# An LSTM cell by a three-element scan, with tanh of i, f, o before that of g, 48-column recurrent matmuls and an output stage on VectorE

### What does this kernel compute?

```python
# RNN and ternary product (layer 0, second half)
h = tanh(h @ Wh + x_t @ Wx + b); x = x + h @ ternary(weight).T
# LSTM (layer 1)
a = x_t @ Wx + b + prev_h @ Wh
i, f, o = sigmoid(a[:, :H]), sigmoid(a[:, H:2*H]), sigmoid(a[:, 2*H:3*H])
g = tanh(a[:, 3*H:])
c = f * prev_c + i * g
h = o * tanh(c)
# decaying sum, then the router, experts, passes and a 4-tap convolution
cum = cumsum(k * v / scale); y = rmsnorm(r * (cum * scale), ln_w); x = x + y @ Wo.T
x = x + routed(x * (1 + gate)) + conv4(x * (1 + gate))
...
```

### What was edited?

The tanh of i, f and o goes to a tile with three elements per sequence, and g has a PSUM bank of its own and a tanh of its own. VectorE forms the f term, and a scan over (0, factor, 1) triples gives the cell in one instruction. Recurrent matmuls read 48 columns of which 40 are zero, so each adds zero to the columns behind its own. Three matmuls of 256 columns that write to free PSUM space end each step. The RNN matmul waits for the tanh of g, and its tanh stands behind that of the cell. The last layer norm finds its reciprocal root by Newton steps in place of Ln and Exp, and GpSimd's output-stage work moves to VectorE.

```diff
+WIDE = 6
...
-        hp = sb("hp", [128, 2, 2, B], F16)
-        gt = sb("gt", [128, 2, 5, B])
-        vv = sb("vv", [128, 2, B])
+        hp = sb("hp", [128, 2, 2, WIDE * B], F16)
+        ga = sb("gate_factors", [128, 2, 3, B, 3])
+        gb = sb("gate_terms", [128, 2, B, 3])
+        cells = sb("cells", [128, 3 * B])
+        half_c = sb("half_cell", [128, B])
...
+            eng.memset(hp[:, :, :, :], 0.0).then_inc(pads, 1)
+            eng.memset(ga[:, :, 0, :, 0], 0.0).then_inc(pads, 1)
+            eng.memset(ga[:, :, 0, :, 2], 1.0).then_inc(pads, 1)
...
-        def cell(c):
-            return PS[:, LB[c % 2], G4 * CHB:G4 * CHB + B]
+        DENSE = 3
+        def cell(t):
+            c, s = divmod(t, CH)
+            if c < 2 or s >= CH - 2:
+                return cells[:, :]
+            return PS[:, (c + 1) % 2, 4 * CHB:4 * CHB + 3 * B]
...
-        def gates(c):
-            return PS[:, LB[c % 2], 0:G4 * CHB]
+        IFO = (G4 - 1) * CHB
+        def candidate(c):
+            if c == 0:
+                return PS[:, LB[0], IFO:IFO + CHB]
+            return PS[:, 6 if c == 1 else c % 2, CHB:2 * CHB]
         def preload_bias(eng, c):
+            n = IFO if c else G4 * CHB
             eng.wait_ge(r_x2, c + 1)
             if c >= 2:
+                eng.wait_ge(l_ifo, (c - 1) * CH)
+            eng.matmul(PS[:, LB[c % 2], 0:n], bL3[0:BR, :], w("gate_rows")[0:BR, 0:n], start=True, stop=False,
+                       skip_group_check=True)
+        def preload_candidate_bias(eng, c, t):
+            if c >= 2:
                 eng.wait_ge(l_g, (c - 1) * CH)
-            eng.matmul(gates(c), bL3[0:BR, :], w("gate_rows")[0:BR, :], start=True, stop=False,
+                eng.wait_ge(r_h, min(c, NCH) * CH)
+            eng.wait_ge(l_t, t)
+            eng.matmul(candidate(c), bL3[0:BR, :], w("gate_rows")[0:BR, IFO:], start=(c + LAG >= NCH), stop=False,
                        skip_group_check=True)
         def preload_gate(eng, c, g):
-            eng.matmul(gates(c).rearrange("p (s g b) -> p s g b", g=G4, b=B)[:, :, g, :],
-                       WxLs[:, g * 128:(g + 1) * 128],
+            if g == G4 - 1:
+                into = candidate(c).rearrange("p (s b) -> p s b", b=B)
+            else:
+                into = PS[:, LB[c % 2], 0:IFO].rearrange("p (s g b) -> p s g b", g=G4 - 1, b=B)[:, :, g, :]
+            eng.matmul(into, WxLs[:, g * 128:(g + 1) * 128],
                        x2[:, c * CHB:(c + 1) * CHB].rearrange("p (s b) -> p s b", b=B), start=False,
                        stop=False, skip_group_check=True)
         def lstm_step(eng, t):
             c, s = divmod(t, CH)
-            def into(g):
-                return gates(c)[:, (s * G4 + g) * B:(s * G4 + g + 1) * B]
+            def into(g, wide=1):
+                if g == G4 - 1:
+                    bank, at = (LB[0], IFO + s * B) if c == 0 else (6 if c == 1 else c % 2, CHB + s * B)
+                else:
+                    bank, at = LB[c % 2], (s * (G4 - 1) + g) * B
+                return PS[:, bank, at:at + wide * B]
+            def recur(g, i, part):
+                return eng.matmul(into(g, WIDE), Wh3[:, i, g * 128:(g + 1) * 128], hp[:, (t - 1) % 2, part, :],
+                                  start=False, stop=True, skip_group_check=True)
             if t == 0:
                 for g in range(G4):
                     mm = eng.matmul(into(g), WhLs[:, g * 128:(g + 1) * 128], H0[:, :], start=False,
                                     stop=True, skip_group_check=True)
-            else:
-                for part, ready, weights in ((0, l_hi, (0, 1, 2)), (1, l_lo, (0, 1))):
-                    eng.wait_ge(ready, t)
-                    for i in weights:
-                        for g in range(G4):
-                            mm = eng.matmul(into(g), Wh3[:, i, g * 128:(g + 1) * 128],
-                                            hp[:, (t - 1) % 2, part, :], start=False, stop=True,
-                                            skip_group_check=True)
+                    if g >= G4 - 2:
+                        mm.then_inc((l_mm, l_gmm)[g - (G4 - 2)], 1)
+                return
+            eng.wait_ge(l_hi, t)
+            for i in range(3):
+                for g in range(G4 - 1):
+                    recur(g, i, 0)
+            if c:
+                eng.wait_ge(r_h, min((c + LAG) * CH + s, T))
+            recur(G4 - 1, 0, 0)
+            eng.wait_ge(l_lo, t)
+            for i in range(2):
+                for g in range(G4 - 1):
+                    mm = recur(g, i, 1)
             mm.then_inc(l_mm, 1)
+            recur(G4 - 1, 1, 0)
+            recur(G4 - 1, 2, 0)
+            recur(G4 - 1, 0, 1)
+            recur(G4 - 1, 1, 1).then_inc(l_gmm, 1)
...
-            elif t == 17:
-                eng.wait_ge(k_var, cb + 1)
-                eng.preload_act_table_set("natural_log_exp_and_others")
-                eng.activation(sd[:, :], PS[:, 7, :], ACT.Ln, bias=eps[:, 0:1]).then_inc(k_rstd, 1)
-                eng.wait_ge(k_rstd, 2 * cb + 1)
-                eng.activation(sd[:, :], sd[:, :], ACT.Exp, scale=-0.5).then_inc(k_rstd, 1)
-                eng.preload_act_table_set("exp_and_others")
+            elif t == 16:
+                eng.wait_ge(k_newton, 2)
+                eng.activation(rs4[:, :], lf4[:, :], ACT.Exp, scale=-0.5 * LN2 / 2 ** 23, bias=eps[:, 1:2])\
+                   .then_inc(k_guess, 1)
...
+            elif k == 16:
+                eng.wait_ge(t_at, p + 1)
+                eng.tensor_tensor(x3[:, S], x2[:, S], at[i][:, :], ALU.add).then_inc(t_x3, 1)
+                eng.wait_ge(t_x3, p + 1)
+                eng.tensor_tensor(vp[:, V].rearrange("p (t b) -> p t b", b=B),
+                                  x3[:, S].rearrange("p (t b) -> p t b", b=B),
+                                  g1[:, :].unsqueeze(1).to_broadcast([128, PT, B]), ALU.mult).then_inc(t_vv, 1)
+            elif k == 17:
+                if p == 0:
+                    eng.wait_ge(v_pad, 1)
+                eng.wait_ge(t_vv, p + 1)
+                src, by = tap(0)
+                conv(1, eng.tensor_scalar(cva[i][:, :], src, by, w("fcb"), ALU.mult, ALU.add))
+                src, by = tap(1)
+                conv(2, eng.scalar_tensor_tensor(cva[i][:, :], src, by, cva[i][:, :], ALU.mult, ALU.add))
+            elif k == 18:
+                src, by = tap(2)
+                conv(3, eng.scalar_tensor_tensor(cva[i][:, :], src, by, cva[i][:, :], ALU.mult, ALU.add))
+            elif k == 27:
+                src, by = tap(3)
+                conv(4, eng.scalar_tensor_tensor(cva[i][:, :], src, by, cva[i][:, :], ALU.mult, ALU.add))
+                conv(5, eng.tensor_tensor(cva[i][:, :], cva[i][:, :], x3[:, S], ALU.add))
...
+        def keep_clock(eng, c):
+            free = PS[:, LB[(c + 1) % 2], 256:512]
+            for i in range(DENSE):
+                eng.matmul(free, w("identb"), pick32[:, 0:free.shape[1]], start=False, stop=True,
+                           skip_group_check=True)
...
+                            if c > LAG:
+                                eng.wait_ge(l_g, t + 1)
                             rnn_step(eng, c * CH + s)
+                        if s == CH - 2 and c + 1 < NCH:
+                            preload_rnn(eng, c + 1)
                         if c <= NCH:
                             if s == 0:
                                 ternary(eng, c - 1)
                             elif s == 1:
                                 preload_bias(eng, c - 1)
-                            elif s <= G4 + 1:
+                            elif s < G4 + 1:
                                 preload_gate(eng, c - 1, s - 2)
-                        if s == CH - 2 and c + 1 < NCH:
-                            preload_rnn(eng, c + 1)
+                            elif s == CH - 2:
+                                preload_candidate_bias(eng, c - 1, t)
+                            elif s == CH - 1:
+                                preload_gate(eng, c - 1, G4 - 1)
                         last_pe(eng, t)
                         tail_at(tail_pe, eng, t)
+                        keep_clock(eng, c)
                 for t in range(T, T + AFTER):
                     tail_at(tail_pe, eng, t)
@@ -1822,17 +1883,25 @@
                 for c in range(LAG, NCH + LAG):
                     for s in range(CH):
                         t = (c - LAG) * CH + s
-                        eng.wait_ge(l_mm, t + 1)
+                        if c == LAG:
+                            eng.wait_ge(l_gmm, t + 1)
+                        else:
+                            eng.wait_ge(l_mm, t + 1)
                         if t >= 2:
                             eng.wait_ge(l_h, t - 1)
-                        eng.activation(gt[:, t % 2, 0:G4, :],
-                                       PS[:, LB[c % 2], s * G4 * B:(s + 1) * G4 * B]
+                        eng.activation(ga[:, t % 2, :, :, 1],
```

(173 more changed lines are left out.)

### Where does the old version spend its time?

How to read it: one execution, slowest core, us unless ns; L and a number is a source line. 1 busy time by engine, 2 the same in 40 slices (tenths; PEclk the granted TensorE clock), 3 DMA queues, 4 the chain that set the end, 5 groups by cost and what they waited for, 6 DMA issues and landing times. The chain is left out here.

```text
span 752.7 us, 15323 instructions
## 1 busy us (share of the span) xinstructions
PE 622.2 (83%) x5434; PEld 495.1 (66%) x5434; DVE 588.0 (78%) x1544; ACT 453.5 (60%) x1124; POOL 426.8 (57%) x362
## 2 busy tenths in 40 slices
PE   6999688598886988769778879989999999898664
PEld 4333355386654866548658778878888888787553
DVE  4432989999999999999899995446666676767666
ACT  2525798988989899899788872343333333333221
POOL 0650699979999799999988990010220303030223
PEclk9999799979998999989889996555555555555555
DMA  9102134402344033330223310000000000000000
GB/s 368 57 0 77 42 112 147 113 15 98 112 120 112 17 98 119 113 111 25 90 83 100 112 57 1 3 2 2 1 7 2 6 3 4 2 6 2 5 6 7
DMA packets 21419, 44.34 MB, mean 59 GB/s; under 512 B 2400, under 2 KB 3552, under 8 KB 20960
## 3 DMA queue, kind: packets, MB, share of 16 engines
q1 hardware_dynamic: 21344, 43.37, 17.9%
HBM read 42.31 MB, written 1.05 MB: 58 GB/s over the span
## 5 line engine op out<-in xcount | busy, mean ns | idle before, releaser
L1208 PE MATMUL PS<-cf,hC 128*128 128x128 f32 x1024 | 144.8, 288 | 27.1 <-DVE hC L1392 14.8
L1208 PEld LDWEIGHTS PS<-cf,hC 128*128 128x128 f32 x1024 | 123.5, 149 | 50.0 <-POOL hC L1365 20.4
L1145 PE MATMUL PS<-hp,Wh 128*128 128x8 f16 x2540 | 92.8, 170 | 30.2 <-DVE hp L1864 28.5
L1145 PEld LDWEIGHTS PS<-hp,Wh 128*128 128x128 bf16 x2540 | 85.4, 106 | 47.7 <-DVE hp L1864 44.6
L1828 ACT ACTIVATE gt<-PS 128x32 f32<-128x32 f32 x128 | 25.2, 197 | 143.5 <-PE PS L1145 135.7
L1365 POOL TENSOR_TENSOR hC<-p,Crow 128x1024 f32<-128x1024 f32 x43 | 101.7, 2368 | 15.2 <-DVE p L1405 11.0
L1335 POOL TENSOR_TENSOR mid<-dtu,Brow 128x1024 f32<-128x1024 f32 x43 | 103.0, 2397 | 7.2 <-DVE dtu L600 5.6
L1405 DVE TENSOR_TENSOR_SCAN p<-PS,mid 128x1024 f32<-128x1024 f32 x44 | 99.9, 2278 | 3.2 <-POOL mid L1335 1.5
L1405 DVE TENSOR_TENSOR_SCAN p<-mid,PS 128x1024 f32<-128x1024 f32 x42 | 95.2, 2272 | 2.6 <-PE PS L1237 1.5
L1287 ACT ACTIVATE PS<-dt,Aneg 128x512 f32<-128x512 f32 x130 | 84.2, 681 | 9.0 <-DVE p L1405 4.2
L1302 ACT ACTIVATE p<-dtuT,p 128x256 f32<-128x256 f32 x190 | 82.2, 498 | 2.2 <-PE PS L1231 2.1
(11 more groups left out here) (332 smaller groups left out, 1318.3 us busy)
## 6 DMA issues: line engine op xcount, KB each, us to landing
Crow<-rows_bc SPq DMA_DIRECT2D x66, 256.0 KB, 3.2
Brow<-rows_bc SPq DMA_DIRECT2D x65, 256.0 KB, 3.4
p<-pack SPq DMA_DIRECT2D x1, 4133.0 KB, 16.4
cb<-conb SPq DMA_DIRECT2D x1, 1184.0 KB, 18.8
p<-pack SPq DMA_DIRECT2D x1, 1024.0 KB, 7.1
p<-pack SPq DMA_DIRECT2D x1, 528.5 KB, 3.6
rows_bc<-dtr SPq DMA_DIRECT2D x4, 128.0 KB, 3.2
y<-res SPq DMA_DIRECT2D x8, 64.0 KB, 1.6
```

The costliest lines, as they stand in the source:

```text
L1145: mm = eng.matmul(into(g), Wh3[:, i, g * 128:(g + 1) * 128], hp[:, (t - 1) % 2, part, :], start=False, stop=True, skip_group_check=True)
L1208: mm = eng.matmul(PS[:, YB[q], at:at + 128], hC[g % RING][:, h, (2 * q + b) * 128:(2 * q + b + 1) * 128], ident, start=(n == 0 and at == 0 ...
```

### How long did it take before?

| | |
|---|---|
| profiled execution | 754.67 us, span 752.7 us, mean granted clock 0.766 |
| TensorE, its weight loads | 622.2 us (83%), 495.1 us (66%) |
| VectorE, ScalarE, GpSimd | 588.0, 453.5 and 426.8 us |
| L1145, recurrent matmul of 8 columns | x2540, mean 170 ns |
| L1091, f32 matmul of the RNN step | x254, mean 344 ns |
| L1828, tanh of four gates | x128, mean 197 ns |
| L1851, first cell operation | x128, mean 180 ns |

### Faster or slower?

Change in run time: +10.5%.

The kernel got slower: 834.18 us against 755.20 us, a ratio of 1.105 (95% interval 1.103 to 1.107). One of the four executions, at 858.14 us with a mean granted clock of 0.766 instead of 0.800 to 0.808, is a slow one and is not in that ratio. The LSTM steps account for the loss. From the first to the last tanh of the gates it was 270.0 us before (457.2 to 727.2 us) and is 350.2 us now (456.6 to 806.8 us), so a step went from 2.13 to 2.76 us on average; 127 steps at 0.63 us more make 80 us.

A forecast was written before the change was run, and what follows sets the result against it. It took LSTM steps as bound by their dependent chain or, when fuller, by TensorE's order; 112 steps at 1.95 us and 16 at 1.7 give 246 us against 269, 23 off 755: 732 us, range 712 to 752.

The forecast's parts named there:

- the clock then stays at 2.4 GHz for most of the stage: LSTM steps: wider recurrent matmuls and three dense ones of 256 columns were assumed to lift TensorE's clock from 1.2 GHz.
- The price of a step at the full clock: Full LSTM step at 2.4 GHz: about 2.0 us, with 1.95 taken for 112 steps.
- The gain at the full clock: LSTM steps at 2.4 GHz: 246 us against 269, so 23 us off the kernel's 755.
- One VectorE operation off the chain: LSTM step's dependent path from tanh to next matmul: one VectorE operation fewer, 0.20 us from one to the next.
- the chain alone: LSTM step with little beside it, bound by its dependent operations: 1.7 us, taken for 16 steps, against 1.91 before.
- The way to the other side: LSTM steps if the clock stays at 1.2 GHz: over 3.3 us each, about 900 us in all; slower 0.16.

### Why was the prediction wrong?

**The main cause.** The change pays for a higher clock with extra columns, and got the higher clock only in a part of the LSTM steps. At a granted clock of 0.50, the 1.2 GHz level, which held in the middle of the stage (about 550 to 778 us), these columns are pure cost: with recurrent matmuls of 8 columns again and no dense ones, and the clock low from 476 us on, the kernel took 774.53 us in place of 834.18, so about 60 of the 79 us lost are theirs. Both kinds count: with the 48 columns kept and only the dense matmuls taken out it took 803.08 us. That it is the level and not the columns as such was shown by adding more: with six dense matmuls a step in place of three the granted clock was 1.00 from 456 to 736 us and the kernel took 770.71 us, 63.5 us less than with three.

**The second cause.** The RNN matmul must wait for the tanh of g, whose bank it writes, and everything behind it in TensorE's queue waits too: 0.27 us of idle time a step. With the extra columns taken out, moving that matmul behind the step's preload and output-stage matmuls brought the kernel from 18.2 to 4.0 us above the kernel before of the same series, about 14 us. The Trainium skill gives the reason for such a wait: "PSUM — Partial Sum Buffer", in the section on PSUM bank collisions, tells to guard PSUM with semaphores by bank and quadrant, or more simply by bank, and not by address. No run here shows a collision; what the trace shows is the price of the guard. The 60 and 14 us leave about 4 us of the loss (757.75 against 753.75 us, an interval of 1.003 to 1.009 times the kernel before), in which the new cell arithmetic and the work moved off GpSimd are not told apart.

**The step that failed: "the clock then stays at 2.4 GHz for most of the stage".** The prediction assumed it; no row of the kernel before could show it. There the clock was 1.00 under 128-column f32 matmuls and 0.50 in the LSTM stage, with TensorE about 90% busy in both, so busy time did not tell the two apart, and three added matmuls were only hoped to be enough. The trace after shows 1.00 from 460 to about 488.5 us, 0.50 to 509, 1.00 to 550, then 0.50 to about 778.6 us. The Trainium skill, "TensorE: Matmul & The Clock Gate", section on the clock gate, knows these two levels, 1.2 and 2.4 GHz; the trace agrees with its 0.50 and 1.00.

The stretches of the kernel after in which the level changed:

```profile
488.00:492.00 4.00, 3.71 (x34) 3.33 (x35) 2.40 (x19) 1.34 (x7) 0.00 (x0) 0.56 0.00 0
...
508.00:512.00 4.00, 3.45 (x55) 2.84 (x55) 2.50 (x15) 1.28 (x8) 0.00 (x0) 0.88 0.01 2
...
548.00:552.00 4.00, 3.27 (x51) 2.55 (x49) 2.51 (x18) 0.96 (x6) 0.00 (x0) 0.74 0.02 6
...
776.00:780.00 4.00, 3.71 (x54) 3.01 (x52) 2.62 (x17) 1.15 (x7) 0.00 (x0) 0.67 0.02 4
```

TensorE's timeline after, around the fall that lasted:

```profile
547.04 0.39 PE L1100 MATMUL PS<-hr,p 128*128 128x8 f32 x2 [0.27 <-ACT gate_terms L1897]
...
548.06 0.41 PE L1168 MATMUL PS<-hp,Wh 128*128 128x48 f16 x10
548.65 0.42 PE L1168 MATMUL PS<-hp,Wh 128*128 128x48 f16 x10 [0.18 <-DVE hp L1940]
549.35 0.39 PE L1100 MATMUL PS<-hr,p 128*128 128x8 f32 x2 [0.27 <-ACT gate_terms L1897]
...
549.93 0.82 PE L1845 MATMUL PS<-cb 128*128 128x256 bf16 x3
550.54 1.01 PE L1168 MATMUL PS<-hp,Wh 128*128 128x48 f16 x20
```

Before it, one step took 2.31 us (547.04 to 549.35) instead of 2.04, with the recurrent matmuls idle for 0.18 us until the lower part of h was there; the next twenty already take 1.01 us instead of 0.66. The earlier fall, near 488.5 us, came 5 us after a step of 2.28 us (481.55 to 483.83) with 0.25 us of added idle time. That these gaps are what made the clock fall is a reading of two places and was not tried; steps with 0.27 and 0.75 us of idle time (before 783.92 and 786.08 us) still ran at 1.00 up to 788.5 us. So why the clock fell where it did stays open. What was tried is the remedy: six dense matmuls a step held the clock at 1.00, and with the RNN matmul last three dense ones held it at 0.92 to 1.00 up to 696 us.

**The price of a step at the full clock was right.** Forecast about 2.0 us: 0.66 for the recurrent matmuls, 0.71 for the work beside them, 0.32 for the dense ones and 0.3 of waiting for g. Measured 2.04 us: 0.67, 0.78, 0.32 and 0.27.

**The gain at the full clock was mis-sized in one term.** "One VectorE operation off the chain" is not there: the f term needs the first tanh, and the scan comes behind it, so two dependent VectorE operations still stand between tanh and tanh. From the first tanh to h it was 0.92 us before (481.90 to 482.82 us, light step at the half clock) and 1.03 us after (602.58 to 603.61). The end of that stretch before:

```profile
482.82 0.17 DVE L1864 TENSOR_TENSOR hp<-oo,tc 128x8 f16<-128x8 f32 x1 [0.16 <-ACT tc L1835]
```

What did shorten is the way from the first recurrent matmul to that tanh: 0.71 us at the full clock (with the extra columns and the RNN matmul last) against 0.76 before at the half clock. It waits for sixteen matmuls now and not for twenty, and at another clock; the two are not told apart. So the chain alone, forecast at 1.7 us, took 1.96 with the RNN matmul last, against 1.91 before. Even with the clock up for most of the stage and the RNN matmul out of the way the kernel took 745.78 us, about 8 us less than before (753.75 in the same series) and not 23.

**The way to the other side was named, with the wrong size.** A low clock was forecast to give over 3.3 us a step and about 900 us. The price was near: at 0.50 a fuller step took 3.36 us and a light one 2.83, and the 72 steps from 550 to 778.6 us about 3.2 on average. But the clock was up for some 40 of the 128 steps, so the kernel took 834 us. The low clock got too small a chance, 0.16, for a state that the whole stage was in before.

### What carries over to other kernels?

Matmuls that only keep TensorE's clock up cost at the low clock what they are meant to save at the high one, so read the granted clock of the stretch after adding them: here three a step lost 31 us against none, while six gained 32. Before that, take idle time out of TensorE's queue: one matmul that waits in program order ahead of ready work cost about 14 us at the low clock, and with the extra columns in place its position made the difference between a clock of 0.50 for most of the stage and one of 0.92 to 1.00 up to 696 us (834 against 746 us). And compare what a new instruction replaces by the dependent operations between two fixed points, not by the count of instructions.

### What did the hardware show that was not expected?

TensorE was busy for 36.55 of 40 us with the granted clock at 0.50 all the while, and for 35.06 of 40 us at 1.00 with six dense matmuls: the busy share of the records does not tell the level. At 0.50 twenty recurrent matmuls of 48 columns took about 1.01 us, at 1.00 about 0.66, which is close to the 0.72 us of twenty with 8 columns at 0.50. Nor was the low level left soon: after the fall near 550 us it lasted for about 229 us of much the same work, and rose 7 us after the RNN's last matmul (771.95), with which the wait for g ended. That this is why it rose was not tried.
